# DLRM tower: the second dense layer as one unit of 512 columns instead of two of 256

### Which function is being tuned?

```python
e = stack([tbl_f[ids[:, f]] for f in range(32)], axis=1)      # 2048 x 32 x 64
z = einsum('bne,hne,bnh->bn', e[:, ROW], kernel, e[:, COL])   # 496 pairs
h = concatenate([z, dense_ctx], axis=1)                       # 512 columns
h = maximum(h @ W_top1 + b_top1, 0)                           # 512 -> 512
h = maximum(h @ W_top2 + b_top2, 0)                           # 512 -> 256
y = h @ W_top3                                                # 256 -> 1
```

### What does the change do?

The two l2 units become one use of psE, at step 101: it fills columns 0 to 255 with the first half of the layer's outputs and 256 to 511 with the second, signals once, and ScalarE evicts both halves one behind the other at the place of the first, (101, 10). The use and the eviction at 109 and (106, 7) are gone. `LAST_STEP` and `LAST_OUT` had the same values as `MLP_STEP` and `MLP_OUT` and still have.

```diff
-MLP_STEP = {('l1', 0): 76, ('l1', 1): 83, ('l1', 2): 87, ('l1', 3): 97, ('l2', 0): 101, ('l2', 1): 109}
-MLP_OUT = {('l1', 0): (77, 3), ('l1', 1): (81, 1), ('l1', 2): (87, 8), ('l1', 3): (92, 1), ('l2', 0): (101, 10), ('l2', 1): (106, 7)}
+DENSE_UNITS = {'l1': ((0,), (1,), (2,), (3,)), 'l2': ((0, 1),)}
+MLP_STEP = {('l1', 0): 76, ('l1', 1): 83, ('l1', 2): 87, ('l1', 3): 97, ('l2', 0): 101}
+LAST_STEP = MLP_STEP
+MLP_OUT = {('l1', 0): (77, 3), ('l1', 1): (81, 1), ('l1', 2): (87, 8), ('l1', 3): (92, 1), ('l2', 0): (101, 10)}
+LAST_OUT = MLP_OUT
...
                 elif what == "l2":
-                    last = nc.scalar.activation(h2T[:, m, :], psE[:, 0:2 * P], ACT.Relu, bias=b2c[:, m:m + 1])
+                    for k, j in enumerate(DENSE_UNITS[what][m]):
+                        last = nc.scalar.activation(h2T[:, j, :], psE[:, k * 2 * P:(k + 1) * 2 * P], ACT.Relu, bias=b2c[:, j:j + 1])
...
-                    dense_layer(what, x, m, psE[:, :] if what == "l3" else psE[:, 0:2 * P]).then_inc(bank_full, 1)
+                    for k, j in enumerate(DENSE_UNITS.get(what, ((0,),))[m]):
+                        last = dense_layer(what, x, j, psE[:, :] if what == "l3" else psE[:, k * 2 * P:(k + 1) * 2 * P])
+                    last.then_inc(bank_full, 1)
```

More of the change, by code:

```diff
@@ L58 @@
 Z_OUT = ((38, 10), (70, 1))
-MLP_STEP = {('l1', 0): 76, ('l1', 1): 83, ('l1', 2): 87, ('l1', 3): 97, ('l2', 0): 101, ('l2', 1): 109}
-LAST_STEP = {('l1', 0): 76, ('l1', 1): 83, ('l1', 2): 87, ('l1', 3): 97, ('l2', 0): 101, ('l2', 1): 109}
-MLP_OUT = {('l1', 0): (77, 3), ('l1', 1): (81, 1), ('l1', 2): (87, 8), ('l1', 3): (92, 1), ('l2', 0): (101, 10), ('l2', 1): (106, 7)}
-LAST_OUT = {('l1', 0): (77, 3), ('l1', 1): (81, 1), ('l1', 2): (87, 8), ('l1', 3): (92, 1), ('l2', 0): (101, 10), ('l2', 1): (106, 7)}
+DENSE_UNITS = {'l1': ((0,), (1,), (2,), (3,)), 'l2': ((0, 1),)}
[3 more added lines that the diff above has]
+LAST_OUT = MLP_OUT
 L3_BURST = 4
@@ L165, in dlrm_tower @@
     M1, M2 = H1 // P, H2 // P
+    U1, U2 = len(DENSE_UNITS["l1"]), len(DENSE_UNITS["l2"])
+    assert sum(DENSE_UNITS["l1"], ()) == tuple(range(M1)) and sum(DENSE_UNITS["l2"], ()) == tuple(range(M2))
     SLOTS, ORDERED = plan(NF)
@@ L302, in dlrm_tower @@
     for t in range(PAIRS - 1):
-        order = [ordinal["l1", t, m] for m in range(M1)]
-        order += [ordinal["l2", t, m] for m in range(M2)] + [ordinal["l3", t, 0]]
-        assert order == sorted(order) and (t == 0 or ordinal["l2", t - 1, M2 - 1] < ordinal["l1", t, 0])
+        order = [ordinal["l1", t, m] for m in range(U1)]
+        order += [ordinal["l2", t, m] for m in range(U2)] + [ordinal["l3", t, 0]]
+        assert order == sorted(order) and (t == 0 or ordinal["l2", t - 1, U2 - 1] < ordinal["l1", t, 0])
         assert NS * t + BURSTS_AT[t][-1] <= uses[order[0]][0]
-        assert uses[order[M1 - 1]][0] < NS * (t + 2) + (BURSTS_AT + [BURST_STEP])[t + 2][bursts - 1]
+        assert uses[order[U1 - 1]][0] < NS * (t + 2) + (BURSTS_AT + [BURST_STEP])[t + 2][bursts - 1]
     uses_at = {}
@@ L515, in evacuate @@
                         act.wait_ge(weights_in, 5 * 16)
-                    last = nc.scalar.activation(h1T[:, m, :], psE[:, 0:2 * P], ACT.Relu, bias=b1c[:, m:m + 1])
+                    for k, j in enumerate(DENSE_UNITS[what][m]):
+                        last = nc.scalar.activation(h1T[:, j, :], psE[:, k * 2 * P:(k + 1) * 2 * P], ACT.Relu, bias=b1c[:, j:j + 1])
                 elif what == "l2":
-                    last = nc.scalar.activation(h2T[:, m, :], psE[:, 0:2 * P], ACT.Relu, bias=b2c[:, m:m + 1])
+                    for k, j in enumerate(DENSE_UNITS[what][m]):
+                        last = nc.scalar.activation(h2T[:, j, :], psE[:, k * 2 * P:(k + 1) * 2 * P], ACT.Relu, bias=b2c[:, j:j + 1])
                 else:
```

### What does the profiler show before the change?

The page is one execution under the profiler, slowest core; times in us unless marked ns, Lnnn a source line. Parts: engine busy times, 40 slices in busy tenths (PEclk is TensorE's granted clock), DMA queues, the critical chain, the costliest instruction groups (busy, mean ns, idle before and its releaser), DMA issues.

```text
span 763.9 us, 18488 instructions
## 1 busy us (share of the span) xinstructions
PE 730.5 (96%) x5488; PEld 448.2 (59%) x5488; DVE 713.5 (93%) x699; ACT 675.5 (88%) x5261; POOL 539.4 (71%) x560
## 2 busy tenths in 40 slices
PE   4779999899989999999999999999999999999998
PEld 2545545556555675666656666666756666556655
DVE  0689998999999999999999999999999999989994
ACT  1678996889999899998999899998999989998984
POOL 6777777777777778777787778877787777882110
DMA  4455511111111111111111111111111111110000
GB/s 114 94 139 147 160 27 30 27 27 28 28 28 28 27 26 22 27 27 25 25 22 28 28 25 24 25 28 25 26 22 27 28 25 26 21 24 4 3 1 1
DMA packets 33188, 28.10 MB, mean 37 GB/s; under 512 B 19776, under 2 KB 20800, under 8 KB 33088
## 3 DMA queue, kind: packets, MB, share of 16 engines
q0 software_dynamic: 16384, 16.81, 12.1%
q1 hardware_dynamic: 16704, 10.11, 4.9%
HBM read 26.87 MB, written 0.01 MB: 35 GB/s over the span
## 4 chain that ended last, share of the span: by engine, by line
PE 76%; ACT 9%; DVE 5%; issue 5%; POOL 4%; DMA 0%; DVEq 0%; POOLq 0%
PE T L768 30%; PE T L756 18%; PE psZ L793 10%; PE psE L710 10%; ACT prod L540 8%; PE psE L695 4%; POOL E_low L467 4%; DVE prod L619 2%; DVE prod_t L601 1%; PE psZ L705 1%; DVE z L648 1%; ACT eT L511 1%; PE T L815 1%; POOL E_high L467 0%; DVE prod L622 0%
## 5 line engine op out<-in xcount | busy, mean ns | idle before, releaser
L540 ACT ACTIVATE prod<-prod 128x64 f32<-128x64 f32 x2554 | 610.7, 248 | 10.5 <-DVE prod L619 4.5
L540 ACT ACTIVATION_READ_ACCUMULATOR prod<-prod 128x1 f32 x2554 | 496.1, 194 | 0.0
L768 PE MATMUL T<-kst,eT 64*128 64x512 f32 (+3 forms) x2304 | 327.2, 414 | 10.6 <-ACT eT L511 3.4
L467 POOL DMA_INDIRECT E_low<-tbl,idx x256 | 241.7, 944 | 84.6 <-issue 62.5
L467 POOL DMA_INDIRECT E_high<-tbl,idx x256 | 242.0, 945 | 73.9 <-issue 59.6
L619 DVE TENSOR_TENSOR prod<-T,E_low 128x1024 f32<-128x1024 f32 x192 | 229.9, 1217 | 26.8 <-DMA E_low<-tbl,idx 22.2
L601 DVE TENSOR_TENSOR prod_t<-T,eT 128x1024 f32<-128x1024 f32 x192 | 232.0, 1217 | 7.9 <-PE psZ L793 3.1
L768 PEld LDWEIGHTS T<-kst,eT 64*128 64x128 f32 x2304 | 176.1, 188 | 92.0 <-issue 38.9
L756 PE MATMUL T<-eT,kst 64*128 64x256 f32 x1536 | 202.1, 387 | 2.6 <-DVE prod L622 1.1
L756 PEld LDWEIGHTS T<-eT,kst 64*128 64x128 f32 x1536 | 140.9, 187 | 76.1 <-issue 31.2
L648 DVE TENSOR_REDUCE z<-prod 128x16 f32<-128x1024 f32 (+18 forms) x179 | 155.0, 876 | 1.0 <-POOL prod L477 1.0
(11 more groups left out here) (44 smaller groups left out, 212.9 us busy)
## 6 DMA issues: line engine op xcount, KB each, us to landing
kst<-K_T SPq DMA_DIRECT2D x28, 256.0 KB, 3.2
E_low<-tbl,idx POOLq DMA_INDIRECT x256, 2.5
E_high<-tbl,idx POOLq DMA_INDIRECT x256, 2.4
w<-W_top SPq DMA_DIRECT2D x1, 1024.0 KB
kst<-K_T SPq DMA_DIRECT2D x4, 192.0 KB, 3.3
w<-W_top SPq DMA_DIRECT2D x1, 512.0 KB
z<-dense_ctx SPq DMA_DIRECT2D x16, 8.0 KB
idx<-ids SPq DMA_DIRECT2D x1, 224.0 KB
```

The lines of the kernel that those rows point to most:

```text
L467: nc.gpsimd.indirect_dma_start(out=embeddings(t, b, g)[:, f % GF, :], out_offset=None, in_=tables[f], in_offset=bass.IndirectOffsetOnAxis( ...
L540: last = nc.scalar.activation(x, x, ACT.Copy, accum_out=z[:, b, Z_COLUMNS[s][m]:Z_COLUMNS[s][m] + 1])
L768: last = nc.tensor.matmul(T[:, s_ring(t, n), bank + m * D:bank + (m + w) * D], eT[rows, i // 2, b * P:(b + 1) * P], kst[rows, at + m * D:a ...
```

### How long did it take before?

| | |
|---|---|
| time, median of 3 runs (lowest, highest) | 767.54 us (766.63, 768.11) |
| the profiled execution: its time, its span | 765.83 us, 763.9 us |
| PE (TensorE matmuls) busy | 730.5 us, 96% |
| DVE (VectorE) busy | 713.5 us, 93% |
| ACT (ScalarE) busy | 675.5 us, 88% |
| POOL (GpSimd) busy | 539.4 us, 71% |
| chain that ended last | PE 76%, ACT 9%, DVE 5%, issue 5%, POOL 4% |
| l2: matmul records, evictions | 112, 14 of 457 ns mean |
| TensorE's granted clock | 1.0 |

### What did the forecast say?

TensorE was taken to bound the kernel around the second dense layer, with VectorE nearly as full. Seven pairs at 1.2 us give at most 8.4 us, taken as 7.5 after absorption: 775.0 us, range 769.0 to 779.0.

### Faster or slower?

The edit cost 1.4% of the run time.

| | before | after |
|---|---|---|
| time, median | 767.76 us (4 runs, 766.63 to 768.11) | 778.15 us (4 runs, 777.36 to 778.96) |
| ratio | | 1.0144, 95% interval 1.0132 to 1.0157 |
| span of the profiled execution | 763.9 us | 777.0 us |

The kernel became slower by 10.4 us, where 7.5 us were forecast (775.0 us); 778.15 lies inside the stated range. The first fence is the page of after: span, busy time of each engine, and the chain that ended last.

What follows compares the result with a forecast made beforehand.

Steps and rivals of the forecast that it cites:

- TensorE sets the pace here and VectorE is nearly full: Around the second dense layer: TensorE bounds the kernel, VectorE's rows stand end to end, and a delay of either can reach the end.
- nothing is saved, since no matmul and no eviction goes: Four matmuls, 1.92 us, only move from step 109 to 101, making a 3.84 us block; the moved eviction costs the same.
- VectorE would idle about 1.6 us: Behind the block at step 101: product 38 comes 1.92 us later, so VectorE idles about 1.6 us.
- a lead of 0.3 to 0.4: Before the change, VectorE took product 38 at 359.99, 0.3 to 0.4 us after TensorE delivered it at about 359.6.
- TensorE gets its 1.92 us back at step 109, fills T and waits about 1.1 us: The unit at step 109 is gone, but T holds three products only; TensorE fills it and waits about 1.1 us near 373.
- the transposes come about 1.2 us late: The transposes at 382.00 come about 1.2 us late in each pair, with ScalarE and the chain behind them.
- some of 7 x 1.2 us would be absorbed in later idle stretches: Over seven pairs: at most 8.4 us, less where later idle stretches of VectorE absorb some; 7.5 us taken.
- The other side: VectorE's short waits before the transposes at 382.00 absorb its lateness; one handshake, some 0.1 us per pair, is saved: 766.9 us.

### Why was the prediction right in its direction and short in size?

The main cause: seven times per run TensorE now works 3.65 us on end for the dense layer instead of twice 1.92 us some 12 us apart. VectorE takes the products that TensorE writes into T, a ring of three, and was only some 0.1 us behind TensorE there, so it sits idle for 1.56 us. It makes good little of this, TensorE later finds T full and waits, and the next transposes come 1.48 us late in each pair; 7 x 1.48 = 10.4 us, and the medians differ by 10.4 us (767.76 and 778.15). So exact an agreement is chance in part: in the two profiled executions the seven stretches from the first block on add up to 10.9 us. The cause was shown from several sides: one unit, one signal and one pair of evictions, but the matmuls apart, took 767.27 us; the block with its evictions apart took 778.42 us; six matmuls and two took 770.79 us; the block eight steps later took 777.76 us.

Point by point:

- *That TensorE sets the pace here and VectorE is nearly full.* Right. Cutting VectorE's sums behind this place alone, with the units apart, left the time at 766.59 us beside 766.30; so VectorE's own work does not set it while TensorE keeps delivering.
- *That nothing is saved, since no matmul and no eviction goes.* Right but for 0.19 us: sixteen matmul records on end took 3.65 us, not 2 x 1.92 = 3.84.
- *That VectorE would idle about 1.6 us: the 1.92 us less a lead of 0.3 to 0.4.* The number came out, 1.56 us in the trace, but by luck: two errors cancel. The first product behind the block came 1.73 us later and not 1.92, and the lead was about 0.1 us. Where VectorE waited for this product, it started 1.18 us after TensorE's first matmul of it (366.83 after 365.65 with the whole block, 362.15 after 360.97 with six matmuls in it). By the same 1.18 us the product was ready at 359.90 in the kernel before (358.72 + 1.18), and VectorE took it at 359.99. The prediction had it ready at 359.6, from half of a row that held two products.
- *That TensorE gets its 1.92 us back at step 109, fills T and waits about 1.1 us.* Right as a wait, a little short in size. The block stands behind product 37 of the pair's 64; from its start TensorE took 17.46 us to the start of product 49 instead of 16.36. With the 0.19 us saved, that is a wait of 1.29 us. Only 0.69 of it stands in the trace as idle time; the rest is inside a row of 52 records that took 4.33 us.
- *That the transposes come about 1.2 us late.* This is the term that was mis-sized: 1.48 us. Behind product 49 TensorE lost another 0.37 us. T was full once more: product 52 started at 382.32, when VectorE had just finished 49 (381.05 and 1.22 us). The sum is 1.29 + 0.37 - 0.19 = 1.47 us; the prediction stopped at the first wait. VectorE's side says the same. Counted from the block's start it was 1.73 us late at product 42 and 1.47 us late at product 53, the last ahead of the transposes, so it made good 0.26 us, where the prediction counted on 0.4 (1.6 down to 1.2). With six matmuls in the block it was 0.87 and 0.61 us late at the same products: 0.26 us again.
- *That some of 7 x 1.2 us would be absorbed in later idle stretches, so 7.5 us.* This did not happen. From block to block the pairs took 1.45 to 1.71 us longer, each of them, the first and the last too.
- *The other side: VectorE's lateness taken up by its short waits before the transposes, 766.9 us.* VectorE had only 0.2 to 0.3 us of such waits there in the kernel before (the largest: a product at 378.96, the next at 380.33, where products without a wait start 1.13 us apart). Even with 1.9 us less work for VectorE per pair the change still took 772.08 us, 5.5 us more than the units apart with the same sums cut. Before step 109 VectorE then met TensorE's own delay of 1.73 us, and only 0.80 of the 1.9 us lay behind that place.

What stays open: whether a place exists in the pair where VectorE has enough in hand for the whole block; steps 101 and 109 were tried, no others.

### What carries over to other kernels?

When work is moved on the engine that feeds a short ring, the total per iteration says little: compare the length of the longest stretch in which it feeds nothing with what the consumer has in hand at that place. To read what it has in hand, take the time from the producer's first instruction of a product to the consumer's start at a place where the consumer waited (here 1.18 us), and count from it; half of a merged row put it 0.2 to 0.3 us wrong. If both engines are over 90% busy, count nearly all of the consumer's idle time as lost (here 1.48 of 1.56 us per pair, and about 0.6 of 0.69), not only the first wait that it causes; the producer's later credit cannot pass through a full ring. Splitting such a block costs one more handshake, which here could not be measured (767.27 us with one, 767.67 with two).

### What did the runs show of the hardware?

TensorE's granted clock was below full in some executions of every kernel, the one before too (its runs had means from 0.995 to 1.0). In the profiled executions that show a dip it lies between 20 and 80 us. The rows are the windows 40 to 60 us of the profiled executions, before and then after (busy us of PE, PEld, DVE, ACT, POOL, then the clock, DMA share, GB/s):

```profile
40.00:60.00 20.00, 17.15 (x128) 9.56 (x127) 17.80 (x19) 15.63 (x123) 15.12 (x17) 1.00 0.51 132
```

```profile
40.00:60.00 20.00, 18.44 (x111) 11.47 (x111) 15.37 (x16) 14.98 (x117) 15.12 (x17) 0.83 0.50 140
```

Both programs are the same up to there. A mean of 0.83 is a third of the 20 us at the lower of the two levels (1.2 instead of 2.4 GHz); in windows of 5 us it was 0.50, 0.82, 1.00 and 1.00. From 20 to 40 us TensorE had been busy 14.58 us in this run, and 14.38 us in the run where the clock did not fall. The first block of the second layer began 2.2 us later in the run with the dip; that the dip is the whole reason is not shown. The two spans differ by this much ahead of anything that the change touches, so a pair of profiles is compared stretch by stretch.
